# Smaller groups of scores and values on TensorE, and transfers issued at other points, in a fused attention and expert kernel

## The edit

On PE the scores of the first half follow the second query product, ahead of the two key products; the second state part moves up between the first two value projections; each quarter of the values is cut in two, and the halves stand between value projections, transposes of the keys and transposes of the input; the last quarter comes ahead of the running state, and the own chunk of the running state becomes the last group of the pass. VectorE masks both score pieces ahead of the group moments, and cuts out the states after the softmax steps instead of before them. GpSimd forms the gates after the decayed queries. SyncE stores the normed rows and loads a later input once the first query product is done, and stores the output and loads the residual once the first key product is done.

```diff
@@ -383,6 +383,17 @@
             sp.dma_start(s1[:], w1[0].rearrange("(h p) f -> p h f", p=P)).then_inc(w_in, 16)
 
             def one(b, par):
+                f, l = b + 1, b + 1
+
+                if has(f):
+                    sp.wait_ge(qk_mm, 4 * f + 1)
+                if has(l):
+                    sp.wait_ge(xn_ready, TT * l + TT)
+                    sp.dma_start(xn_v[l], xn[:]).then_inc(xn_stored, 16)
+                    if has(l + 2):
+                        sp.dma_start(xb[1 - par][:], x_v[l + 2]).then_inc(x_in[1 - par], 16)
+                if has(f):
+                    sp.wait_ge(qk_mm, 4 * f + 3)
                 if has(b - 2):
 
                     sp.wait_ge(res_ready, 2 * b - 2)
@@ -391,12 +402,6 @@
 
                     sp.wait_ge(out_stored, max(16 * b - 16, 0))
                     sp.dma_start(res[:], x_v[b - 1]).then_inc(res_in, 16)
-                if has(b + 2):
-
-                    sp.wait_ge(xn_ready, TT * b + 3 * TT)
-                    sp.dma_start(xn_v[b + 2], xn[:]).then_inc(xn_stored, 16)
-                    if has(b + 4):
-                        sp.dma_start(xb[par][:], x_v[b + 4]).then_inc(x_in[par], 16)
 
             passes(one)
             sp.wait_ge(res_ready, 2 * B)
@@ -477,9 +482,9 @@
                 if has(f):
                     biased(f, fp, 2)
                     biased(f, fp, 3)
-                    gates(f)
                     for h in range(DH):
                         decayed(f, fp, h)
+                    gates(f)
 
             def first(b, par):
                 one(b, par)
@@ -713,12 +718,12 @@
                     route.take_top(dve, 0, sbk[:, 0, :])
                 if b in (MID, B):
                     softmax(b, par)
-                for h in range(DH):
-                    if has(b):
-                        masked(b, h)
-                    if has(a):
+                if has(b):
+                    masked(b, 0)
+                    masked(b, 1)
+                if has(a):
+                    for h in range(DH):
                         group_moments(a, h)
-                if has(a):
                     group_averages(a)
                     group_means(a)
                 if b == MID:
@@ -738,11 +743,10 @@
                 if has(a):
                     for j in range(2):
                         residual(a, j)
-                if has(f):
-                    states(f, fp)
-
                 if b not in (MID, B):
                     softmax(b, par)
+                if has(f):
+                    states(f, fp)
                 if b == B:
                     for r in range(Routing.LAST_PASS_ROUNDS // 2, Routing.LAST_PASS_ROUNDS):
                         route.whole_round(dve, 1, r)
@@ -834,29 +838,30 @@
                         last = pe.transpose(fb[h][:, at:at + P], k32[fp][:, g, m * P:(m + 1) * P], ident)
                 last.then_inc(kt_ready, 1)
 
-            def scores(b, par, z):
-
-                if z == 0:
+            def scores(b, par, c):
+
+                z = c // 2
+                if c == 0:
                     pe.wait_ge(s_ready, 4 * b)
                     pe.wait_ge(k32_ready, 2 * b + 2)
                     pe.wait_ge(tm_ready, b + 1)
                     pe.wait_ge(qm_ready, 2 * b + 2)
-                else:
+                elif c == 2:
                     if has(b - 1):
                         pe.wait_ge(gs_ready, b)
                     if b == MID:
                         pe.wait_ge(route.rows_ready, 1)
                     pe.wait_ge(s_ready, 4 * b + 2)
-                for c in (2 * z, 2 * z + 1):
-                    for h in range(DH):
-                        for s in range(2):
-                            toks = slice(c * P + s * SUB, c * P + (s + 1) * SUB)
-                            for p in range(PAIRS):
-                                rows = slice(32 * p, 32 * p + 32)
-                                at = (c - 2 * z) * 256 + h * P
-                                last = pe.matmul(sbk[s * SUB:(s + 1) * SUB, p, at:at + P], k32[par][rows, h, toks],
-                                                 qm[par][rows, h, :, toks], start=True, stop=True)
-                last.then_inc(s_mm, 1)
+                for h in range(DH):
+                    for s in range(2):
+                        toks = slice(c * P + s * SUB, c * P + (s + 1) * SUB)
+                        for p in range(PAIRS):
+                            rows = slice(32 * p, 32 * p + 32)
+                            at = (c - 2 * z) * 256 + h * P
+                            last = pe.matmul(sbk[s * SUB:(s + 1) * SUB, p, at:at + P], k32[par][rows, h, toks],
+                                             qm[par][rows, h, :, toks], start=True, stop=True)
+                if c % 2:
+                    last.then_inc(s_mm, 1)
 
             def inter(b, par, z):
 
@@ -875,24 +880,24 @@
                                       qd[par][rows, h, g * SUB:(g + 1) * SUB], start=g in (1, 2) and h == 0,
                                       stop=False, skip_group_check=True)
 
-            def values(b, par, c):
+            def values(b, par, c, h):
 
                 z = c // 2
                 pe.wait_ge(vm_ready, TT * b + TT)
                 pe.wait_ge(s_ready, 4 * b + 2 * z + 2)
-                for h in range(DH):
-                    for a in range(2):
-                        for s in range(2):
-                            rows = slice(s * SUB, (s + 1) * SUB)
-                            for p in range(PAIRS):
-                                out_rows = slice(32 * p, 32 * p + 32)
-                                at = h * 256 + c * SUB
-                                src = (c - 2 * z) * 256 + h * P + a * SUB
-                                col = a * D + h * P + 32 * p
-                                last = pe.matmul(ob[out_rows, s, at:at + SUB], vm[par][rows, c, col:col + 32],
-                                                 s_sb[z][rows, p, src:src + SUB], start=False, stop=a == 1,
-                                                 skip_group_check=True)
-                last.then_inc(av_done, 1)
+                for a in range(2):
+                    for s in range(2):
+                        rows = slice(s * SUB, (s + 1) * SUB)
+                        for p in range(PAIRS):
+                            out_rows = slice(32 * p, 32 * p + 32)
+                            at = h * 256 + c * SUB
+                            src = (c - 2 * z) * 256 + h * P + a * SUB
+                            col = a * D + h * P + 32 * p
+                            last = pe.matmul(ob[out_rows, s, at:at + SUB], vm[par][rows, c, col:col + 32],
+                                             s_sb[z][rows, p, src:src + SUB], start=False, stop=a == 1,
+                                             skip_group_check=True)
+                if h:
+                    last.then_inc(av_done, 1)
 
             def running_state(b, f, fp, own_half):
 
@@ -961,10 +966,11 @@
                 if has(f):
                     query_key(b, f, 0)
                     query_key(b, f, 1)
-                    query_key(b, f, 2)
                 if has(b):
                     scores(b, par, 0)
-                if has(f):
+                    scores(b, par, 1)
+                if has(f):
+                    query_key(b, f, 2)
                     query_key(b, f, 3)
                 if has(a):
                     for h in range(DH):
@@ -973,6 +979,9 @@
                     inter(b, par, 0)
                 if has(f):
                     value_gate(b, f, 0)
+                if has(b):
+                    inter(b, par, 1)
+                if has(f):
                     value_gate(b, f, 1)
                 if b == B:
 
@@ -983,36 +992,42 @@
 
                     pe.wait_ge(s_ready, 4 * b + 2 if b == MID else 4 * B)
                     route.turn_rows(pe, 0 if b == MID else 1, sbk[:, 2, :])
+                if has(b):
+                    values(b, par, 0, 0)
                 if has(f):
                     value_gate(b, f, 2)
                 if has(b):
-                    scores(b, par, 1)
+                    scores(b, par, 2)
+                    scores(b, par, 3)
+                    values(b, par, 0, 1)
                 if has(f):
                     value_gate(b, f, 3)
                 if has(b):
-                    inter(b, par, 1)
+                    values(b, par, 1, 0)
                 if has(f):
                     turn_keys(f, fp, 0)
                 if has(b):
-                    values(b, par, 0)
-                    values(b, par, 1)
+                    values(b, par, 1, 1)
                 if has(f):
                     turn_keys(f, fp, 1)
                 if has(b):
-                    values(b, par, 2)
+                    values(b, par, 2, 0)
                 if has(l):
-                    for h in range(DH):
-                        turn_x(b, l, h)
+                    turn_x(b, l, 0)
+                if has(b):
```

(17 more changed lines are left out.)

## The program it belongs to

```python
def attn(x, Wq, bq, Wk, bk, Wv, bv, Wo, bo, gamma, beta):      # x is the normed input
    q, k, v = split_heads(x @ Wq + bq), split_heads(x @ Wk + bk), split_heads(x @ Wv + bv)
    scores = einsum('bhid,bhjd->bhij', q, k) * mask            # mask[i, j] = 0.95**(i-j), i >= j
    out = einsum('bhij,bhjd->bhid', scores, v)
    out = out.transpose(0, 2, 1, 3).reshape(B, S, D) @ Wo + bo
    return group_norm(out) * gamma + beta                      # over each head's channels and all tokens

def ffn(x, gate_w, w1, w2):
    probs = softmax(x @ gate_w)
    top_p, top_idx = top_k(probs transposed to (B, E, T), 128)
    h = gelu(x[top_idx] @ w1)                                  # for each expert
    y = (h @ w2) * top_p
    return zeros.at[top_idx].add(y)

xn = layernorm(x)
return x + attn(xn, ...) + ffn(xn, ...)
```

## The kernel as it stood

| what | before |
|---|---|
| time, median of 3 runs | 2489.22 us (2487.41 to 2489.69) |
| the profiled execution: its time, its span | 2482.65 us, 2480.8 us |
| mean granted clock of PE over the span | 0.975 |
| PE busy | 2323.8 us, 94% |
| DVE, ACT, POOL busy | 1305.8, 990.0, 1277.9 us |
| PE busy from 400 to 550 us (attention stage) | 136.4 of 150 us |
| PE busy from 1200 to 2480 us (expert stage) | 1264.9 of 1280 us |
| the query products of successive passes begin at | 502.7, 531.8, 561.0 us |
| the queue "instruction" (q8) | 194 packets, 3.18 MB |

### Its profile

The page is one execution under the profiler, slowest core; times in us unless marked ns, Lnnn a source line. Parts: engine busy times, 40 slices in busy tenths (PEclk is TensorE's granted clock), DMA queues, the critical chain, the costliest instruction groups (busy, mean ns, idle before and its releaser), DMA issues.

```text
span 2480.8 us, 76765 instructions
## 1 busy us (share of the span) xinstructions
PE 2323.8 (94%) x31948; PEld 2024.0 (82%) x31948; DVE 1305.8 (53%) x2531; ACT 990.0 (40%) x1801; POOL 1277.9 (52%) x2088
## 2 busy tenths in 40 slices
PE   6999999889999995899999999999999999999997
PEld 5777777777777773789999999999999999999996
DVE  2455545466655556764455445545544554555443
ACT  4555555555545552333333333333333333333332
POOL 4334344433343342556666666666666666665453
PEclk9999999999999997899999999999999999999998
DMA  3122222222222211322332323323223323223222
GB/s 121 54 85 73 71 71 74 85 71 78 72 79 71 71 54 50 91 43 47 78 51 44 80 47 63 65 44 82 42 49 78 49 44 81 47 47 47 45 49 26
DMA packets 129262, 156.22 MB, mean 63 GB/s; under 512 B 11008, under 2 KB 118656, under 8 KB 129024
## 3 DMA queue, kind: packets, MB, share of 16 engines
q0 software_dynamic: 49152, 67.14, 16.7%
q1 hardware_dynamic: 79872, 85.54, 10.8%
HBM read 85.53 MB, written 67.11 MB: 62 GB/s over the span
## 4 chain that ended last, share of the span: by engine, by line
PE 58%; POOL 1%; DVE 1%; issue 0%; DMA 0%; ACT 0%; POOLq 0%; DVEq 0%; ACTq 0%
PE hidden L1295 28%; PE y L1310 27%; PE xt L1282 2%; POOL out L1148 0%; POOL xg L1138 0%; DMA out<-y,scatter_idx 0%; DVE best_index L204 0%; DVE g_hi L1262 0%; DVE best L200 0%; DMA xg<-xn_rows,step_idx 0%; DVE g_lo L1264 0%; DVE rows L208 0%; DVE xt_lo L1251 0%; ACT y L1197 0%; ACT g L1211 0%
## 5 line engine op out<-in xcount | busy, mean ns | idle before, releaser
L1148 POOL DMA_INDIRECT out<-y,scatter_idx x256 | 430.7, 1683 | 412.1 <-ACT y L1197 352.6
L1262 DVE CAST g_hi<-g 128x512 fp32r<-128x512 f32 x512 | 289.7, 566 | 667.6 <-ACT g L1211 665.2
L1310 PE MATMUL y<-w_hi,g_hi 128*128 128x256 f32 x2048 | 571.3, 279 | 0.3 <-ACT y L1197 0.3
L1310 PE MATMUL y<-w_lo,g_hi 128*128 128x256 f32 x2048 | 565.8, 276 | 0.0
L1310 PE MATMUL y<-w_hi,g_lo 128*128 128x256 f32 x2048 | 565.6, 276 | 0.0
L1211 ACT ACTIVATE g<-hidden 128x512 f32<-128x512 f32 x512 | 306.8, 599 | 402.9 <-PE hidden L1295 402.9
L1295 PE MATMUL hidden<-xt_hi,w_lo 128*128 128x512 f32 x1024 | 404.5, 395 | 0.0
L1295 PE MATMUL hidden<-xt_lo,w_hi 128*128 128x512 f32 x1024 | 402.7, 393 | 0.0
L1295 PE MATMUL hidden<-xt_hi,w_hi 128*128 128x512 f32 x1024 | 399.5, 390 | 1.5 <-DVE xt_lo L1251 1.5
L1264 DVE TENSOR_TENSOR g_lo<-g,g_hi 128x512 fp32r<-128x512 f32 x512 | 386.2, 754 | 17.6
L1310 PEld LDWEIGHTS y<-w_hi,g_hi 128*128 128x128 f32 x2048 | 384.6, 188 | 0.5 <-ACT y L1197 0.5
(11 more groups left out here) (150 smaller groups left out, 3615.1 us busy)
## 6 DMA issues: line engine op xcount, KB each, us to landing
x<-in_x SPq DMA_DIRECT2D x32, 512.0 KB, 5.6
w_stage<-in_w SPq DMA_DIRECT2D x16, 1024.0 KB, 6.1
xn_rows<-xn SPq DMA_DIRECT2D x32, 512.0 KB, 3.7
res<-in_x SPq DMA_DIRECT2D x32, 512.0 KB, 4.0
out<-res SPq DMA_DIRECT2D x32, 512.0 KB, 2.9
xg<-xn_rows,step_idx POOLq DMA_INDIRECT x256
out<-y,scatter_idx POOLq DMA_INDIRECT x256, 3.9
cst<-in_cst SPq DMA_DIRECT2D x1, 436.0 KB, 4.2
```

Of the source, the lines that this page charges most:

```text
L1148: pool.indirect_dma_start(out_rows, bass.IndirectOffsetOnAxis(sidx[:, k:k + 1], 0), y[:, k, :], None, compute_op=ALU.add).then_inc(scatter ...
L1262: dve.tensor_copy(g_hi[:, m, :], g32[m % 4][:]).then_inc(gh_ready, 1)
L1310: last = pe.matmul(yb[k % 2][:, 0:D], g_[:, m, cols], w[par][:, m, :], start=i == 0, stop=i == 3 * FT - 1)
```

## On the chip

Change in run time: -3.2%.

The kernel after takes 2406.09 us (median of 4 runs, 2403.71 to 2408.24), beside 2488.31 us for the kernel before in the same comparison: ratio 0.9676, 95% interval 0.9656 to 0.9695, about 80 us less. The profiled execution took 2407.18 us.

The account below looks back on a forecast made before the run. PE was taken to set the attention stage's pace, losing 2.6 us a pass for missing code. 2.1 us saved less 0.3 us new wait gives 1.8 us a pass, 58 us over 32 passes: 2489 - 58 = 2431 us, range 2402 to 2472.

Parts of the forecast that it names:

- What bounds the stage: Attention stage: PE sets the pace, at work for all but some 2.6 us of a 29.2 us pass, read as missing code.
- once the transfers have drained: Small matmuls in the attention stage: PE stops while transfers move (DMA share 0.70) and goes on after they drain (0.03).
- How much of the stops goes: Values and running state in the attention stage: 2.1 of the 2.6 us a pass that PE stands still go.
- the rest: Some of the 2.6 us a pass stays, since the residual load may run beside the second state part and first values.
- The new wait for the states: Scores after the second query product: states end about 3.1 us after the pass does, so PE waits some 0.3 us.
- The term that was left out: Matmuls on PE: the prediction said only that matmul work is the same, and gave the clock no term.
- The sum: Attention stage: 2.1 - 0.3 = 1.8 us a pass, over 32 passes 58 us, all on PE's path.
- The rival that the prediction named: Attention stage: the 2.6 us only move and the states' wait grows to 0.6 us a pass: 2508 us; slower 0.07.

## Looking back

### Why the prediction was right on the direction and the range, and short of the size

**The main cause.** The change took away stops of PE in which its code had not come. They fell mostly at runs of small matmuls (values and running state, 73.9 of 82.7 us), and the longest were long because two 512 KB transfers, issued ahead of the values, ran just then and the code came late beside them. Behind many of them the clock of PE fell, and the change took that away as well (21.4 us of busy time). In the attention stage PE stood still on issue for 82.7 us before and 24.5 us after. With the four transfers moved and the order of the engines left alone the kernel took 2423.09 us, ratio 0.9765; with the order changed and the transfers left alone, 2452.18 us, ratio 0.9863; with both, 2406.09 us, ratio 0.9676. So the transfers bring about 58 us, the new order of the engines, with its spread small groups, 34 us alone and some 22 us on top of the transfers (by the ratios; the medians of these two runs differ by 17 us).

**What bounds the stage: right, but not what ends a stop.** The prediction said that PE sets the pace of the attention stage and loses some 2.6 us a pass, for want of code. The traces bear that out (82.7 us in 32 passes): the ten stops from 440 to 560 us, in both kernels, end 2.3 to 2.8 us after a code packet moved, on a queue of its own, and all stops from 250 to 850 us lie whole multiples of 256 of PE's instructions apart, which is about what one packet brings. The prediction also read that PE goes on once the transfers have drained. In the stop it read this from (2.23 us, up to 525.99 us) the code packet moved at 523.6 us, while data still took 97% of the DMA engines' time. PE went on 2.4 us after it, as it did after packets with no data about (2.3 to 2.8 us). The transfers made the code late; it was the code, and not their end, that PE waited for. In the kernel before, 21 packets that came after more than 380 matmuls and weight loads were 4.3 to 6.2 us behind the one ahead of them, with data moving; with the transfers alone moved there were 7, with no data, 3.4 to 4.1 us behind.

The Trainium skill's page "Runtime: NRT & Kernel Launch", section "Instruction fetch mechanics", says that code comes in blocks of 16 KiB, by the sequencer's own DMA, while the current block runs. The trace agrees with the block (3.18 MB in 194 packets, 16.4 KB each). The same page of the Trainium skill calls the cost of passing from block to block "mostly hidden"; here the measurement decides against it: 82.7 us of the attention stage.

**How much of the stops goes: nearly right, with a wrong reason for the rest.** The prediction took 2.1 us a pass off; it was (82.7 - 24.5) / 32 = 1.8 us. The rest was expected where the residual is loaded, beside the second state part and the first values. It lies instead in the later groups of the pass: 14.7 us at the values (6.0 of it in three stops near the stage's end, 855 to 881 us), 9.1 us at the running state. In none of these stops did data move, from 2 us ahead of the code packet to the end of the stop. So what is left is the pace of the code by itself. With the transfers alone moved, too, PE still stopped for 1.43 us in a window with a DMA share of 0.00.

**The new wait for the states: right in its cause, near in its sum.** It was put at 0.3 us a pass, from softmax steps of 2.4 us and a cut of 0.61 us on VectorE. Measured: 9.1 us in all, 0.28 us a pass. In the pass whose query products begin at 510.80 us the states ended 3.2 us after the last small group (3.1 was forecast). But the wait of some 0.4 us shows in only 15 passes, about 0.2 us a pass, and a single one of 3.2 us near the end of the stage makes up the rest; that the sum is so near is luck in part.

**The term that was left out: the clock.** The prediction kept the time of the matmuls as it was. But PE is busy 21.4 us less for the same 31948 matmuls (2302.4 after 2323.8). Before, after many of the long stops, the granted clock fell to 0.50 and the matmuls behind them ran at the lower of the two levels (1.2 instead of 2.4 GHz) for several microseconds; from 100 to 850 us this happened in 11 places, and the mean there is 0.97. After, the clock holds 1.00 in that stretch. With the transfers alone moved it fell once in that stretch (mean 1.00), and PE was busy 20.7 us less; the longest stop there was 1.6 us. An estimate from the traces has the same size: up to 1000 us PE was at work for 79 us at the lower level before and for 32 us after, and at half the pace these 47 us cost some 24 us. The trace of the kernel before shows these falls, right at the stops that the prediction counted.

The Trainium skill's page "TensorE: Matmul & The Clock Gate", section "HAM oscillation — how this bites in real kernels", tells of the same shape: a wait for data lets the clock drop to half, and the work behind it starts at the lower level. The trace agrees, with 0.50 for some 6 us behind a stop of 2.69 us, but here the wait was for code.

**The sum.** Forecast: 2.1 us of stops less 0.3 us of new wait a pass, 58 us in 32 passes. Measured in the profiles: 58.2 of stops, less 8.3 of added wait for the states (9.1 after 0.8), and 21.4 of busy time, 71.3 of the 75.5 us by which the spans differ; the rest is in waits of about a microsecond each and is not taken apart. Without the clock it would have been 50 us, under the forecast; the 21.4 us of the clock, which the forecast had at nothing, more than make up the gap. The rival that the prediction named, that the stops only move to the new places, did not come about: beside the moved transfers PE ran 76 matmuls in 4.0 us at a DMA share of 0.72 without a stop.

**What stays open.** Why some stops of over 2 us bring a fall of the clock and others don't (2.69 us did at 290 us, 2.23 us did not at 526 us) was not tried, nor was the new order of TensorE, VectorE and GpSimd taken apart into its pieces.

### What to carry to other kernels

Where PE runs unrolled small matmuls and the profile says "issue" in the middle of a group, look at the queue "instruction": if a code packet moves shortly before PE goes on (2.3 to 2.8 us here), stop after stop, the stop is one for code. Issue large transfers at the start of dense products, which use few instructions per microsecond (13 matmuls in 2.9 us here, against 151 small ones in 2.7 us), and cut long runs of small matmuls with dense groups; here the first was worth 58 us, and the new order, of which the second is a part, some 22 us more. Add to the price of a long stop that of the clock behind it: 21 of the 76 us between the two profiles here.

### What was not expected of the hardware

PE's code is not only late when data is in the way: with a DMA share of 0.00 PE still stopped for 1.43 us among the values. PE used 128 of these matmuls, with their weight loads, in 1.51 us (from 521.40 us of the kernel before), while no two code packets from 440 to 560 us were closer than 3.25 us, and PE went on 2.3 to 2.8 us after the packet for which it stood still.
